# Interleaving the experts' stages of neighbouring pairs in a two-layer macaron kernel

## The edit

The stages of the experts are laid in another order. A pair's window now begins with the fetch of the slots of sequence 0, beside the norm and the router of sequence 1 (`second`). Then the scatters of sequence 1 and their fetch lie beside the norm and the router of sequence 0 of the next pair (`ahead`); the ten empty places (`ARRIVAL`) are gone. The next pair's scatters of sequence 0 are issued one after each expert of this pair. To allow it, the order of norms differs between the two sequences, the fetch of sequence 0 waits for the combination and the mixing that use the same buffer, the transposes of the slots are made for each sequence by itself (two for a sequence, instead of three for the pair), and the matrix of sequence 0 waits for the next router's logits.

```diff
         def h1_of(m, s):
-            if (m, s) == (1, 0):
-                return free[:, (2 * NC + 1) * T:(3 * NC + 1) * T].rearrange("p (c t) -> p c t", c=NC)
             return spare[s] if m or s == 0 else free[:, 0:NC * T].rearrange("p (c t) -> p c t", c=NC)
...
-        EXPERTS_LN = (0, 1, 2, 3, 5, 6, 8, 10)
-        MIX_LN = (4, 7, 9, 11, 12, 13, 14, 15)
+        EXPERTS_LN = ((0, 1, 2, 3, 4, 6, 7, 9), (0, 1, 2, 3, 5, 6, 8, 10))
+        MIX_LN = ((5, 8, 10, 11, 12, 13, 14, 15), (4, 7, 9, 11, 12, 13, 14, 15))
...
-        ARRIVAL = 10
...
         def dispatch(m, s):
             steps = []
             for k in range(TOPK):
                 for t in range(0, NT, 2):
                     steps += [("send", m, s, k, t), ("send", m, s, k, t + 1), NEXT]
-            return steps + [("fetch", m, s), NEXT]
+            return steps
...
         def experts(m):
...
+                if m + 1 < len(EXPERTS_PAIR):
+                    steps.append(("send", m + 1, 0, e // NT, e % NT))
             return steps + [NEXT] + [("eo", m, j) for j in range(3)] + [NEXT]
+
+        def arrived(m, s):
+            return [("xd", m, s, 0), ("xd", m, s, 1)]
...
+        def second(m):
+            return [("fetch", m, 0)] + interleave([NEXT, NEXT] + arrived(m, 0), experts_norm(m, 1) + router(m, 1))
+
+        def ahead(m):
+            sent = dispatch(m, 1) + [("fetch", m, 1)]
+            if m + 1 < len(EXPERTS_PAIR):
+                sent = interleave(sent + [NEXT, NEXT], experts_norm(m + 1, 0) + router(m + 1, 0))
+            else:
+                sent += 6 * [NEXT]
+            return sent + arrived(m, 1)
+
         prologue = (experts_norm(0, 0) + interleave(router(0, 0), experts_norm(0, 1))
-                    + interleave(dispatch(0, 0) + [("xd", 0, 0)], router(0, 1))
-                    + interleave(dispatch(0, 1) + [("xd", 0, 1), ("xd", 0, 2)], experts_norm(1, 0) + to_logits(1, 0))
-                    + experts(0) + combine(0, 0) + interleave(prepare(0), from_logits(1, 0))
-                    + combine(0, 1) + [("rep", 0, 1)])
+                    + interleave(dispatch(0, 0) + [("fetch", 0, 0)], router(0, 1)) + arrived(0, 0)
+                    + ahead(0) + experts(0) + combine(0, 0) + prepare(0) + combine(0, 1) + [("rep", 0, 1)])
...
         lay(FIRST, needed(2) - MARGIN - 1,
-            interleave(dispatch(1, 0) + [NEXT, ("xd", 1, 0)], experts_norm(1, 1) + router(1, 1))
-            + dispatch(1, 1) + ARRIVAL * [NEXT] + [("xd", 1, 1), ("xd", 1, 2)] + experts(1) + combine(1, 0) + combine(1, 1))
-
-        def one_pair(m):
-
-            return (experts_norm(m, 0) + router(m, 0) + interleave(dispatch(m, 0) + [NEXT, ("xd", m, 0)],
-                                                                   experts_norm(m, 1) + router(m, 1))
-                    + dispatch(m, 1) + ARRIVAL * [NEXT] + [("xd", m, 1), ("xd", m, 2)] + experts(m))
-
+            second(1) + ahead(1) + experts(1) + combine(1, 0) + combine(1, 1))
+
+        MIXED = (3, 5, 6, 7)
         for k, m in enumerate((2, 3, 4, 5, 6, 7), 1):
-            r = {3: 0, 5: 1, 6: 2, 7: 3}.get(m)
-            steps = one_pair(m) + combine(m, 0)
+            r = MIXED.index(m) if m in MIXED else None
+            steps = second(m) + ahead(m) + experts(m) + combine(m, 0)
...
                 def fetch(m, s):
                     sp.wait_ge(sends[s], SENDS * (m + 1))
+                    if s == 0 and m:
+                        sp.wait_ge(*full("comb", m - 1, s))
+                        if m - 1 in MIXED:
+                            sp.wait_ge(mix_end[s], MIXED.index(m - 1) + 1)
                     sp.dma_start(slots[s], sent[s].rearrange("(c p) n -> p c n", p=P)).then_inc(fetched[s], 16)
...
                 def matrix_chunk(m, s, c):
-                    if c == 1:
-                        dve.wait_ge(*full("xd", m, s))
-                        dve.wait_ge(*full("xd", m, PAIR))
+                    if c == SC - 1:
+                        dve.wait_ge(*full("xd", m, s, 1))
+                        if s == 0 and m + 1 < len(EXPERTS_PAIR):
+                            dve.wait_ge(*full("lg", m + 1, s))
...
                     if r >= PAIRS:
                         last.then_inc(x_done[i], 1)
                     else:
-                        link(last)
+                        last.then_inc(mix_end[s], 1)
+                        dve.wait_ge(mix_end[s], r + 1)
...
-                def slots_turned(m, j):
-                    if j < PAIR:
-                        pe.wait_ge(fetched[j], 16 * (m + 1))
-                    chunk_turns("xd", m, j, lambda s, c: slots[s][:, c, 0:C])
+                def slots_turned(m, s, g):
+                    if g == 0:
+                        pe.wait_ge(fetched[s], 16 * (m + 1))
+                    b = claim("xd", m, s, g)
+                    for i, c in enumerate(range(SC - 1) if g == 0 else (SC - 1,)):
+                        ins = pe.transpose(bank(b, i * P, (i + 1) * P), slots[s][:, c, 0:C], ident[:, :])
+                    ins.then_inc(filled[nth["xd", m, s, g] % 2], 1)
```

More of the change, by code:

```diff
@@ L495, in dispatch @@
                     steps += [("send", m, s, k, t), ("send", m, s, k, t + 1), NEXT]
-            return steps + [("fetch", m, s), NEXT]
+            return steps
         def experts_norm(m, s):
-            return norm(s, EXPERTS_LN[m], PAIR * EXPERTS_PAIR[m] + s)
+            return norm(s, EXPERTS_LN[s][m], PAIR * EXPERTS_PAIR[m] + s)
         def experts(m):
@@ L514, in mixing @@
         def mixing(r, s):
-            return (norm(s, MIX_LN[r], PAIR * (r % PAIRS) + s)
+            return (norm(s, MIX_LN[s][r], PAIR * (r % PAIRS) + s)
                     + [("mix", r, s), NEXT, ("ck", r, s), ("cr", r, s), NEXT, NEXT, ("cv", r, s), NEXT])
@@ L630, in macaron @@
         mix = sem_ring("mix", PAIR)
+        mix_end = sem_ring("mix_end", PAIR)
         ck_sq = sem_ring("ck_sq", PAIR)
@@ L822, in exponentials @@
                     act.activation(ex_sb[s][:, :, :], ex_sb[s][:, :, :], ACT.Exp).then_inc(ex_out[s], 1)
-                def slots_turned(m, j):
-                    b = room("xd", m, j)
-                    if j < PAIR:
-                        copy_step(xd[:, j, 0:BANK], bank(b), "xd", m, j)
-                    else:
-                        copy_step(xd[:, :, BANK:SLOTS_B], bank(b, 0, PAIR * P).rearrange("c (s k) -> c s k", s=PAIR), "xd", m, j)
+                def slots_turned(m, s, g):
+                    lo, hi = (0, BANK) if g == 0 else (BANK, SLOTS_B)
+                    copy_step(xd[:, s, lo:hi], bank(room("xd", m, s, g), 0, hi - lo), "xd", m, s, g)
                 def expert_in(m, e, part):
@@ L940, in norm_stats @@
                 def norm_stats(d, l, i):
-                    if d < PAIR and l in [EXPERTS_LN[m] for m in FIRST_EXPERTS]:
+                    if d < PAIR and l in [EXPERTS_LN[d][m] for m in FIRST_EXPERTS]:
                         dve.wait_ge(x_in[i], 16)
@@ L955, in norm_apply @@
                         dve.wait_ge(k_parts, l)
-                    if d < PAIR and l - 1 in EXPERTS_LN:
-                        dve.wait_ge(sends[d], SENDS * (EXPERTS_LN.index(l - 1) + 1))
+                    if d < PAIR and l - 1 in EXPERTS_LN[d]:
+                        dve.wait_ge(sends[d], SENDS * (EXPERTS_LN[d].index(l - 1) + 1))
                     for t in range(NT):
@@ L1013, in places, with slot_owners @@
                                              row_no[s][:, :, :], ALU.mult, ALU.add).then_inc(rows_in[s], 1)
-                def slot_owners(m, s):
-                    if s == PAIR:
+                def slot_owners(m, s, g):
+                    if g:
                         return
@@ L1068, in mixed @@
                 def mixed(r, s):
-                    l = MIX_LN[r]
+                    l = MIX_LN[s][r]
                     dve.wait_ge(*took("turn", s, l))
@@ L1173, in router1 @@
                     if c == 0:
-                        pe.wait_ge(*took("turn", s, EXPERTS_LN[m]))
+                        pe.wait_ge(*took("turn", s, EXPERTS_LN[s][m]))
                     by_channels(("h1", m, s, c), rw1_sb[:, c * P:(c + 1) * P], cols(xt[s]))
@@ L1208, in positions, with slots_turned @@
                     ins.then_inc(filled[nth["pos", m, s] % 2], 1)
[L1210 to L1218, removed]
-                        pe.wait_ge(fetched[j], 16 * (m + 1))
-                    chunk_turns("xd", m, j, lambda s, c: slots[s][:, c, 0:C])
+                def slots_turned(m, s, g):
+                    if g == 0:
[4 more added lines that the diff above has]
+                    ins.then_inc(filled[nth["xd", m, s, g] % 2], 1)
                 def expert_in(m, e, part):
                     if e == 0 and part == 0:
-                        for j in range(1, PAIR + 1):
-                            pe.wait_ge(*took("xd", m, j))
+                        for s in range(PAIR):
+                            for g in range(2):
+                                pe.wait_ge(*took("xd", m, s, g))
```

(6 more changed lines are left out.)

## The program it belongs to

```python
x = x + 0.5 * moe(ln(x)); x = x + attn0(ln(x)); x = x + 0.5 * moe(ln(x))       # layer 0
x = x + 0.5 * mix(ln(x)); x = x + attn1(ln(x)); x = x + 0.5 * mix(ln(x))       # layer 1

def moe(x):                                  # B=8, T=512, C=128, E=8, hidden 512
    h = relu(x @ rW1 + rb1); h = relu(h @ rW2 + rb2)
    scales = softmax(h @ rW3 + rb3)
    topk_scales, topk_experts = top_k(scales, 2)
    # position of a token among its expert's tokens; those from `capacity` = 80 on are dropped
    dispatched[e, b, pos] = x[b, t]
    eout = relu(dispatched @ eW1[e] + eb1[e]) @ eW2[e] + eb2[e]
    return sum_k topk_scales * eout[e_k, b, pos_k]
```

## The kernel as it stood

| what | before |
|---|---|
| median of 3 runs | 1645.74 us (1639.74 to 1650.26) |
| the profiled execution's own time | 1646.41 us |
| its span | 1644.7 us |
| mean granted TensorE clock (share of full speed) | 0.909 |
| busy: TensorE, VectorE, ScalarE, GpSimd | 1350.5, 931.8, 711.5, 553.7 us |
| share of the span in the chain that ended last: TensorE, VectorE, issue, GpSimd, ScalarE, DMA | 58%, 18%, 8%, 5%, 4%, 3% |

### One profiled run, no edit

The page is one execution under the profiler, slowest core; times in us unless marked ns, Lnnn a source line. Parts: engine busy times, 40 slices in busy tenths (PEclk is TensorE's granted clock), DMA queues, the critical chain, the costliest instruction groups (busy, mean ns, idle before and its releaser), DMA issues.

```text
span 1644.7 us, 25551 instructions
## 1 busy us (share of the span) xinstructions
PE 1350.5 (82%) x8280; PEld 748.6 (46%) x8280; DVE 931.8 (57%) x3688; ACT 711.5 (43%) x1483; POOL 553.7 (34%) x1287
## 2 busy tenths in 40 slices
PE   2877668999799978899799978897989979777785
PEld 1336335544474346444474346443654337343343
DVE  6114446655465465755565556744665465877772
ACT  1222135444444443544444443643444443555453
POOL 1120324333423452334422442434223351344331
PEclk9989779989799989899899989999999989989788
DMA  7000221020302020020202020010201111021100
GB/s 222 7 22 1 82 60 42 12 70 15 90 2 68 24 64 30 12 70 16 90 2 76 18 63 30 28 54 23 81 2 49 34 44 60 1 88 56 41 15 13
DMA packets 49194, 72.97 MB, mean 44 GB/s; under 512 B 7113, under 2 KB 40796, under 8 KB 44454
## 3 DMA queue, kind: packets, MB, share of 16 engines
q1 hardware_dynamic: 41398, 61.72, 12.5%
q10 hardware_dynamic: 3568, 6.22, 1.2%
q0 software_dynamic: 4096, 3.40, 0.8%
HBM read 51.76 MB, written 24.36 MB: 46 GB/s over the span
## 4 chain that ended last, share of the span: by engine, by line
PE 58%; DVE 18%; issue 8%; POOL 5%; ACT 4%; DMA 3%; SPq 1%; POOLq 0%; ACTq 0%; DVEq 0%
PE ps L1143 54%; DVE ps L1109 6%; POOL sent L750 3%; DVE xn L959 2%; PE ps L1155 2%; DMA krep<-k_out 2%; DVE stats L944 1%; PE ps L1343 1%; ACT prob L890 1%; ACT hx L839 1%; POOL prob L781 1%; DVE qmax L1109 1%; DVE mv L947 1%; DVE dispt L1073 1%; DMA k_out<-kparts 1%
## 5 line engine op out<-in xcount | busy, mean ns | idle before, releaser
L1109 DVE CUSTOM_DVE_ANT_0 ps<-ps,mask 128x512 f32<-128x512 f32 (+3 forms) x1024 | 485.8, 511 | 378.0 <-PE ps L1143 375.5
L890 ACT ACTIVATE prob<-ps 128x384 f32<-128x384 f32 (+1 forms) x768 | 391.4, 526 | 406.2 <-PE ps L1143 401.5
L781 POOL TENSOR_SCALAR_AFFINE_SELECT prob<-prob 128x128 f32<-128x128 f32 (+1 forms) x768 | 265.6, 352 | 742.4 <-ACT prob L890 736.8
L1143 PE MATMUL ps<-krep,qrep 96*128 96x512 bf16 (+3 forms) x1024 | 289.4, 325 | 102.2 <-DVE qmax L1109 68.8
L1143 PE MATMUL ps<-qrep,krep 99*128 99x512 bf16 (+3 forms) x1024 | 284.6, 320 | 5.6 <-ACT prob L890 4.3
L1143 PEld LDWEIGHTS ps<-krep,qrep 96*128 96x128 bf16 x1024 | 96.7, 101 | 356.6 <-DVE qmax L1109 194.2
L1143 PE MATMUL ps<-dispt,rw_sb 128*128 128x512 f32 x448 | 202.1, 595 | 1.4 <-ACT dispt L816 0.8
L1143 PE MATMUL ps<-prob,vaug 128*9 128x512 f32 (+3 forms) x2048 | 187.3, 464 | 5.4 <-POOL prob L781 5.4
L750 POOL DMA_INDIRECT sent<-xn,to_row x128 | 126.7, 990 | 67.7 <-issue 35.5
L1109 DVE DVE_READ_ACCUMULATOR2_ANT qmax<- 128x1 f32 x1024 | 143.1, 140 | 0.0
L1143 PEld LDWEIGHTS ps<-dispt,rw_sb 128*128 128x128 f32 x448 | 82.8, 190 | 88.4 <-issue 83.6
(11 more groups left out here) (163 smaller groups left out, 1521.4 us busy)
## 6 DMA issues: line engine op xcount, KB each, us to landing
qrep<-q_out SPq DMA_DIRECT2D x96, 192.0 KB
krep<-k_out SPq DMA_DIRECT2D x96, 192.0 KB
q_out<-qparts SPq DMA_DIRECT2D x16, 384.0 KB, 2.5
k_out<-kparts SPq DMA_DIRECT2D x16, 384.0 KB, 2.5
dispt<-sent SPq DMA_DIRECT2D x16, 342.5 KB, 3.2
ew_sb<-L_ffn_eW ACTq DMA_DIRECT2D x1, 2048.0 KB, 13.6
x<-L_attn_x SPq DMA_DIRECT2D x8, 256.0 KB, 5.0
sent<-xn,to_row POOLq DMA_INDIRECT x128
```

The source lines that it names most:

```text
L781: pool.affine_select(out=v, in_=v, compare_op=ALU.is_ge, fill=0.0, base=0, pattern=blocks_of + [[1, P]], channel_multiplier=-1).then_inc(c ...
L890: act.activation(prob[:, k % PRING, PROB_AT[b]:PROB_TO[b]], bank(B0 + score_bank(k, b), 0, width(b)), ACT.Exp).then_inc(ex, 1)
L1109: ins = dve.tensor_tensor_reduce(out=v, in0=v, in1=mask[:, T - size:T], scale=1.0, scalar=LOWEST, op0=ALU.add, op1=ALU.max, accum_out=qmax ...
L1143: return pe.matmul(o, left, right, start=start, stop=stop, skip_group_check=True)
```

## Measured

Run time went down by 5.1%.

| what | before | after |
|---|---|---|
| median | 1646.49 us (1639.74 to 1650.26, 4 runs) | 1562.45 us (1559.02 to 1563.9, 4 runs) |
| ratio to the kernel before | | 0.9491, 95% interval 0.9456 to 0.9526 |
| span of the profiled execution | 1644.7 us | 1560.2 us |
| busy: TensorE, VectorE, ScalarE, GpSimd | 1350.5, 931.8, 711.5, 553.7 us | 1326.6, 931.0, 711.2, 559.7 us |
| mean granted TensorE clock | 0.909 | 0.924 |

The account below looks back on a forecast made before the run. TensorE was taken as the busiest engine, starved by the side work's fixed order. Gains of 38 (GpSimd-fed waits), 15 (maxima), 3 (keys) and 4 us (clock) less 10 us of costs gave 50 us, so 1596 us, range 1560 to 1637.

Parts of the forecast that it names:

- The first step: Scatters of sequence 1 beside attention alone, then ten empty places: TensorE works 29.17 of 40 us, GpSimd at its busiest.
- The waits that GpSimd feeds: Steady loop: normalised tiles, split maxima and cut probabilities, 31.2 + 11.5 + 5.4 = 48.1 us; some 80%, 38 us, to go.
- poor stretch: Scatters of sequence 1 beside attention alone, then ten empty places: TensorE 29.17 of 40 us, granted clock 0.87.
- Filling the wait behind VectorE's maxima: Steady loop: of 44.5 us TensorE lost behind VectorE's maxima, a third, 15 us, to be filled with router work.
- The empty places: Ten empty places behind the scatters of sequence 1: said to go, with no term of their own in the sum.
- The granted clock: Fewer holes keep TensorE's granted clock up; the poor stretch had 0.87; counted as 4 us gained.
- The key wait: Steady loop: of 11.5 us TensorE lost to replicated keys, 3 us to be filled.
- The costs: Scatters beside experts slow causal cuts; the prologue runs the whole routing of the next sequence: about 10 us back.
- the strongest way to a slower kernel: Scatters beside experts make about 10 us holes in seven pairs, fetch waits hold the queue: 1691 us; slower 0.08.

## Review

### Why the prediction was right, and where its sum was off

The kernel went from 1646.5 to 1562.5 us; the forecast was 1596 us with a range from 1560 to 1637, so direction and range held, the time 2.5 us inside the range's lower edge. The gain was 84 us where the sum said 50. The first step, the starved stretch behind the burst of scatters, held; most of what the sum missed is the ten empty places and the ends of the loop.

**The main cause.** About half of the gain is the burst of scatters that no longer stands beside attention alone. A scatter holds GpSimd for about 1 us, and the causal cuts, the split maxima and the power in the next norm queue behind eight of them. With the scatters alone put ahead of the next router again, the kernel took 1605.0 us, 42.6 us of the 84 back; in one of the holes TensorE fell to 2.30 of 5 us while GpSimd stood at 4.21, and TensorE's waits that GpSimd feeds went from 13.2 to 41.5 us. That edit also left attention alone in those places and drew the router's steps together (8.1 to 20.0 us of waits for its choice of experts), so the queue is not shown to be all of the 42.6 us. About a third of the gain is the ten empty places: put back alone they cost 25.8 us. Both put back together cost 68.9 us, so they add up. The Trainium skill, in "GPSIMD Engine Reference", section "8. Key points", calls GpSimd the only option for indirect DMAs; here all 128 scatters are on its queue, so their neighbours can be chosen but no other engine was tried for them.

**The waits that GpSimd feeds: right.** The prediction took TensorE's waits for normalised tiles, split maxima and cut probabilities, 48.1 us in the loop, and said 38 us of it would go. They fell to 13.2 us, by 34.9. Its poor stretch was read too coarsely: of the 40 us from 560 us on, the scatters of sequence 1 fill 580.4 to 591.1 us, and the hole is the ten microseconds from 585 us on.

**Filling the wait behind VectorE's maxima: wrong.** The prediction had router work fill 15 of the 44.5 us that TensorE lost in waiting for VectorE's maxima. It was 47.5 us over the same heads before and 51.2 us after. In the kernel after the three steady windows with a mixing stage have 12.3 to 12.4 us of it each and the two without one 4.1 us each; why is not shown.

**The empty places: named, but given no term.** The prediction said that they go, and counted only what would fill them. What was missed is what they cost where they stand. In three of the five steady windows they press the rest: the cap on the matmul work of a place is 11 of the list's units with them and 6 without, and with them put back TensorE's waits for the experts' hidden tiles went from 1.8 to 5.7 us. In the other two this cap does not change; there the places stand beside the transport of the second sequence's keys, and the two waits for it went from 3.0 to 11.1 us. Idle time in the loop went from 92.7 to 110.8 us.

**The granted clock: mis-sized.** The prediction counted 4 us for a clock that falls less often. Over the same heads (1155 us before, 1061 after) the mean granted clock went from 0.93 to 0.95; added up over these stretches, the time at the lower of the two levels (1.2 GHz of 2.4) went from 168.4 to 105.9 us, and TensorE's busy time within it from 126.7 to 94.1 us. The same kind of matmul took 634 ns at 0.50 and 379 ns at 1.00, and eight of another kind, which overlap each other, kept TensorE busy for 1.9 and 1.0 us (the rows stand in the last section). By that the 32.6 us are worth some 13 to 15 us, an estimate from these rows. TensorE's busy time fell by 37.6 us in all; the rest of that is not assigned. The Trainium skill, in "TensorE: Matmul & The Clock Gate", section "Part 1: The HAM clock gate", says that the throttled state is the default and that activity releases it. The trace agrees on the release: before the change the clock stood at 0.50 in the hole (590 to 595 us) and at 1.00 from 600 to 605 us, with TensorE at work again. On the default it does not: the first 20 us of the kernel after, without a matmul, stand at 1.00.

**The key wait: under-sized.** The prediction counted 3 us of the wait for the replicated keys; it fell from 11.5 to 3.0 us. With the ten empty places alone put back it was 11.1 us, so this gain belongs to them.

**The costs: right at the start, wrong in their reason and as a net term.** The prediction had 10 us lost, to scatters beside the experts and to a prologue that now runs the whole routing of the next sequence. But the prologue held that norm and router before the change too; what came into it are eight scatters, and its steps stand in another order. VectorE's reciprocal that closes each group of four heads marks the loop's progress: the first did come 13 us later (280.1 against 267.2 us) and the fourth 18.7 us later, the first window now holding the router of the next pair. That router is missing in the last window: from the 44th such mark to the end the kernel is 32.4 us shorter. So the ends give 13.7 us net instead of costing 10. No hole opened beside the experts, which was the strongest way to a slower kernel: a scatter behind each expert left the waits that GpSimd feeds at 13.2 us, 7.7 of them in the last pair, where the scatters of sequence 1 still stand alone.

**Why neither half paid in the kernel before.** There, spreading the burst over eight places alone gained only 13 us (1628.5 against 1641.2), since 24.5 us of waits for late slots came up; taking only the empty places out lost 9 us (1649.7), with 71.9 us of such waits. In the new order each half pays without the other: with the empty places put back the kernel is still 3.4% faster than before, with the burst put back 2.4%. What both need is other work over the way of the slots to DRAM and back, and the next pair's router is that work; no waits for the slots are left in the loop.

What stays open: the last 7 us of the steady windows, how the 42.6 us divide between GpSimd's queue and the places of attention alone, and how the busy time's fall divides beyond the clock.

### What to carry to other kernels

Where a queue of long issues shares an engine with short steps on the main path, lay other matmuls beside it and keep its issues apart. A place left empty for a latency is not free in a schedule of fixed length: it presses other work together, or uncovers another latency beside it. But it may be taken out only when independent work covers that latency, or the wait returns under another name. Judge such a change by the sum of the waits with one root, since the name of the wait changes with the order of the steps.

### What the runs showed of the hardware that was not expected

A hole costs the work behind it as well. In the kernel before TensorE was full again at 4.95 of 5 us with a granted clock of 0.67 after a hole in which the clock had fallen to 0.50. With the burst put back alone, in an execution 15 us over the median of its runs, the clock stayed at 0.50 for 15 us (915 to 930 us), in which TensorE was busy between 2.30 and 4.11 of every 5 us. Two kinds of matmul there, and in the same execution from 940 to 955 us, where the clock stood at 1.00 (count, us that they kept TensorE busy, mean ns of one):

```profile
L1159 PE MATMUL ps<-qrep,krep 99*128 99x512 bf16 x3 | 1.9, 634 | 0.0
L1159 PE MATMUL ps<-prob,vaug 128*9 128x512 f32 x8 | 1.9, 1040 | 0.9 <-POOL prob L798 0.9
```

```profile
L1159 PE MATMUL ps<-prob,vaug 128*9 128x512 f32 x8 | 1.0, 594 | 0.0
...
L1159 PE MATMUL ps<-qrep,krep 99*128 99x512 bf16 x1 | 0.4, 379 | 0.0
```
